# Two expert routings: the gate's products taken from the unnormalized rows, with mean and inverse root applied behind them

## What was changed

In both routings TensorE turns `xr`, the rows as they are, without waiting for the norm. The product of a row with the gate is multiplied by the row's inverse root afterwards, and mean times root times the sum of each gate column is subtracted; the column sums come from a product with ones. In the second routing the gate is first multiplied by gamma on ScalarE (and by beta, for the constant part), `xn` is stored without gamma and beta in one pass instead of two, and the second experts apply both when they take the turned rows out of PSUM, in two instructions instead of one copy. ScalarE's root in the second routing moves behind the third group's copies. The normalized rows are written and stored as before.

```diff
--- before.py
+++ after.py
@@ -1583,6 +1583,8 @@
 
 def route_first(nc, g, ahead_in):
 
     with stage(nc) as (ctx, sem):
         sb = lambda n, s, d: ctx.enter_context(nc.sbuf_tensor(unique(n), s, d))
         ps = lambda n: ctx.enter_context(nc.psum_tensor(unique(n), [128, 512], F32))
@@ -1602,7 +1604,8 @@
         logits, a, b = sb("logits_r", [P, T, NE], F32), sb("a_r", [P, T, NE], F32), sb("b_r", [P, T, NE], F32)
         hot, totals = sb("hot_r", [P, T, NE], F32), sb("totals_r", [P, 2, T, NE], F32)
         top, total, place, kept = (sb(f"{k}_r", [P, T], F32) for k in ("top", "total", "place", "kept"))
-        where = sb("where_r", [P, T], F32)
+        where, gate_sum = sb("where_r", [P, T], F32), sb("gate_sum_r", [P, NE], F32)
+        gate_summed = sem("gate_summed_r")
         psum = [ps(f"p_r{k}") for k in range(4)]
         p_gate, p_count, p_total, p_by_gate = ps("p_gate"), ps("p_count"), ps("p_total"), ps("p_by_gate")
         by_gate = sb("by_gate_r", [NE, N], F32)
@@ -1668,7 +1671,11 @@
 
             @block.tensor
             def _(pe):
-                pe.wait_ge(w_in, 32)
+                def sum_gate():
+                    pe.wait_ge(w_in, 32)
+                    for f in range(F):
+                        mm = nc.tensor.matmul(p_total[0:P, 0:NE], g.ones[:, 0:P], gate[:, f, :], start=(f == 0), stop=(f == F - 1))
+                    mm.then_inc(gate_summed, 1)
 
                 def turn_back(q):
                     pe.wait_ge(gate_read, q + 1)
@@ -1683,6 +1690,8 @@
                     t0, k = QUADS[q]
                     if q >= 1:
                         pe.wait_ge(gate_read, q)
+                    else:
+                        sum_gate()
                     for f in range(F):
                         mm = nc.tensor.matmul(p_by_gate[0:NE, 0:k * P], gate[:, f, :], xT[:, f, t0 * P:(t0 + k) * P],
                                               start=(f == 0), stop=(f == F - 1))
@@ -1690,7 +1699,7 @@
                     if q >= 1:
                         turn_back(q - 1)
 
-                turn_tiles(nc, pe, xn, D, psum, g.ident, turn_read, turned, rows_done, T, gate_quad)
+                turn_tiles(nc, pe, g.xr, D, psum, g.ident, turn_read, turned, then=gate_quad)
                 turn_back(len(QUADS) - 1)
                 pe.wait_ge(hot_ready, 1)
                 pe.wait_ge(consts, 6)
@@ -1706,14 +1715,20 @@
             @block.vector
             def _(dve):
                 step = Step(dve, dve_step)
-                bc = lambda v: v[:, :, None].to_broadcast([P, T, NE])
+                bc = lambda v: v[:, 0:T, None].to_broadcast([P, T, NE])
                 layer_norm(nc, dve, step, g.xr, xn, stats, small, rows_done, var_ready, root_done, measured=True)
+                V = nc.vector
+                mean, rstd = small[:, 0, :], small[:, 1, :]
+                dve.wait_ge(w_in, 32)
+                dve.wait_ge(gate_summed, 1)
+                step(V.tensor_copy(gate_sum[:], p_total[0:P, 0:NE]))
+                step(V.tensor_tensor(where[:], mean, rstd, ALU.mult))
+                step(V.tensor_tensor(b[:], bc(where), gate_sum[:, None, :].to_broadcast([P, T, NE]), ALU.mult))
+                step(V.tensor_tensor(b[:], gate_b[:, None, :].to_broadcast([P, T, NE]), b[:], ALU.subtract))
                 dve.wait_ge(gated, len(QUADS))
-                dve.wait_ge(w_in, 32)
                 dve.wait_ge(consts, 6)
-                V = nc.vector
-                step(V.tensor_tensor(logits[:], p_gate[0:P, 0:T * NE].rearrange("p (t e) -> p t e", e=NE),
-                                     gate_b[:, None, :].to_broadcast([P, T, NE]), ALU.add))
+                step(V.tensor_tensor(logits[:], p_gate[0:P, 0:T * NE].rearrange("p (t e) -> p t e", e=NE), bc(rstd), ALU.mult))
+                step(V.tensor_tensor(logits[:], logits[:], b[:], ALU.add))
                 step(V.tensor_reduce(top[:], logits[:], AX.X, ALU.max))
                 V.tensor_tensor(a[:], logits[:], bc(top), ALU.subtract).then_inc(exp_asked, 1)
 
@@ -2304,6 +2319,8 @@
 
 
 
     with stage(nc) as (ctx, sem):
         sb = lambda n, s, d: ctx.enter_context(nc.sbuf_tensor(unique(n), s, d))
         ps = lambda n: ctx.enter_context(nc.psum_tensor(unique(n), [128, 512], F32))
@@ -2319,7 +2336,9 @@
         token, second = sb("token_z", [P, NT], F32), sb("second_z", [P, NT], F32)
         part, rest = sb("part_z", [P, 2, T], F32), sb("rest_z", [P, 2, T], F32)
         stats, small = sb("stats_z", [P, T, 6], F32), sb("small_z", [P, 4, T], F32)
-        gb = sb("gb_z", [P, 2, D], F32)
+        wide_wr, by_column = sb("wide_wr_z", [128, F, 2, NE], F32), sb("by_column_z", [P, 2, NE], F32)
+        offsets = sb("offsets_z", [P, T, NE], F32)
+        wide_ready, summed = sem("wide_ready_z"), sem("summed_z")
         wr, br = sb("wr_z", [128, F, NE], F32), sb("br_z", [P, NE], F32)
         rev, tri = sb("rev_z", [P, NE], F32), sb("tri_z", [P, P], F32)
         number = sb("number_z", [P, NT], F32)
@@ -2337,14 +2356,15 @@
         dve_step, turned, turn_read = sem("dve_step_z"), sem("turned_z"), sem("turn_read_z")
         consts, gated, asked, answered = sem("consts_z"), sem("gated_z"), sem("asked_z"), sem("answered_z")
         picked, counted, marked, listed = sem("picked_z"), sem("counted_z"), sem("marked_z"), sem("listed_z")
-        xn_out, halfway = sem("xn_out_z"), sem("halfway")
+        xn_out = sem("xn_out_z")
         NQ = len(QUADS)
 
         with nc.Block() as block:
             @block.sync
             def _(sp):
                 for k, v in enumerate((g.L1_ffn_gamma, g.L1_ffn_beta)):
-                    sp.dma_start(gb[:, k, :], v[None, :].to_broadcast([P, D])).then_inc(gamma_in, 16)
+                    for f in range(F):
+                        sp.dma_start(g.norm_cols[:, k, f:f + 1], v[f * 128:(f + 1) * 128, None]).then_inc(gamma_in, 16)
                 sp.dma_start(wr[:], g.L1_ffn_Wr.rearrange("(f i) e -> i f e", i=128)).then_inc(wr_in, 16)
                 sp.dma_start(br[:], g.L1_ffn_br[None, :].to_broadcast([P, NE])).then_inc(wr_in, 16)
                 for e in range(NE):
@@ -2375,7 +2395,12 @@
 
             @block.scalar
             def _(act):
-                root(nc, act, small[:, 1, :], small[:, 3, :], var_ready, root_done)
+                act.wait_ge(gamma_in, 64)
+                act.wait_ge(wr_in, 32)
+                for f in range(F):
+                    for k in range(2):
+                        nc.scalar.activation(wide_wr[:, f, k, :], wr[:, f, :], ACT.Copy,
+                                             scale=g.norm_cols[:, k, f:f + 1]).then_inc(wide_ready, 1)
 
                 def take_gate(q):
                     t0, k = QUADS[q]
@@ -2388,6 +2413,8 @@
                         act.wait_ge(turned, n + 1)
                         nc.scalar.copy(xT[:, f, t0 * P:(t0 + k) * P], bank[n % 4][:, 0:k * P]).then_inc(turn_read, 1)
                         n += 1
+                    if q == 2:
+                        root(nc, act, small[:, 1, :], small[:, 3, :], var_ready, root_done)
                     if q >= 1:
                         take_gate(q - 1)
                 take_gate(len(QUADS) - 1)
@@ -2396,7 +2423,11 @@
 
             @block.tensor
             def _(pe):
-                pe.wait_ge(wr_in, 32)
+                def sum_columns():
+                    for f in range(F):
+                        mm = nc.tensor.matmul(bank[7][0:P, 0:2 * NE], g.ones[:, 0:P], wide_wr[:, f].rearrange("p k e -> p (k e)"),
+                                              start=(f == 0), stop=(f == F - 1))
+                    mm.then_inc(summed, 1)
 
                 def turn_back(q):
                     pe.wait_ge(gate_read, q + 1)
@@ -2411,14 +2442,17 @@
                     t0, k = QUADS[q]
                     if q >= 1:
                         pe.wait_ge(gate_read, q)
+                    else:
+                        pe.wait_ge(wide_ready, 2 * F)
+                        sum_columns()
                     for f in range(F):
-                        mm = nc.tensor.matmul(bank[6][0:NE, 0:k * P], wr[:, f, :], xT[:, f, t0 * P:(t0 + k) * P],
+                        mm = nc.tensor.matmul(bank[6][0:NE, 0:k * P], wide_wr[:, f, 0, :], xT[:, f, t0 * P:(t0 + k) * P],
                                               start=(f == 0), stop=(f == F - 1))
                     mm.then_inc(gate_done, 1)
                     if q >= 1:
                         turn_back(q - 1)
 
-                turn_tiles(nc, pe, xn, D, bank[0:4], g.ident, turn_read, turned, rows_done, T, gate_quad)
+                turn_tiles(nc, pe, g.xr, D, bank[0:4], g.ident, turn_read, turned, then=gate_quad)
                 turn_back(len(QUADS) - 1)
                 pe.wait_ge(picked, 1)
                 pe.wait_ge(consts, 6)
@@ -2438,12 +2472,19 @@
                 V = nc.vector
                 bc = lambda v: v[:, :, None].to_broadcast([P, T, NE])
                 per_expert = lambda b: b[0:P, 0:T * NE].rearrange("p (t e) -> p t e", e=NE)
```

(19 more changed lines are left out.)

## The program it belongs to

```python
def _layernorm(x, axis=-1, eps=1e-05):
    m = jnp.mean(x, axis=axis, keepdims=True)
    v = jnp.var(x, axis=axis, keepdims=True)
    return (x - m) / jnp.sqrt(v + eps)
...
# first expert layer: top 1 of 8, each expert takes at most C = ceil(1.25 * T / 8) rows
logits = x @ gate_w + gate_b            # x = _layernorm(nodes)
probs = jax.nn.softmax(logits, axis=-1)
idx = jnp.argmax(probs, axis=-1)
...
# second expert layer: top 2 of 8; its input x = _layernorm(nodes) is normalized once more
xn = (x - mu) * jax.lax.rsqrt(var + EPS) * gamma + beta
logits = jnp.einsum('bsd,de->bse', xn, Wr) + br
top_vals, top_idx = jax.lax.top_k(logits, K)
...
h = jax.nn.gelu(jnp.einsum('bsd,dh->bsh', xn, W1[e]) + b1[e], approximate=False)
y_e = jnp.einsum('bsh,hd->bsd', h, W2[e]) + b2[e]
```

## Where the time went without the edit

| What | Value |
|---|---|
| Time, median of 3 (lowest to highest) | 2031.44 us (2030.98 to 2035.49) |
| Profiled execution, its own time / its span | 2032.29 us / 2030.6 us |
| Busy share of the span: PE, DVE, ACT, POOL | 84%, 47%, 25%, 17% |
| Granted TensorE clock, mean | 0.925 of full speed |
| First routing, 696 to 735 us: PE busy, DVE busy, granted clock, DMA share | 26.99 us, 16.58 us, 0.82, 0.68 |
| Second routing up to its logits, 1634 to 1678 us: the same | 23.76 us, 30.71 us, 0.71, 0.91 |
| Second logits: begin, and VectorE's idle time for PE before them | 1677.94 us, 9.68 us |
| Second experts, 1717 to 1985 us: PE busy, DVE busy, granted clock | 249.71 us, 86.00 us, 0.99 |

### Its profile

The page is one execution under the profiler, slowest core; times in us unless marked ns, Lnnn a source line. Parts: engine busy times, 40 slices in busy tenths (PEclk is TensorE's granted clock), DMA queues, the critical chain, the costliest instruction groups (busy, mean ns, idle before and its releaser), DMA issues. The chain is left out here.

```text
span 2030.6 us, 31139 instructions
## 1 busy us (share of the span) xinstructions
PE 1711.1 (84%) x10397; PEld 1185.9 (58%) x10397; DVE 946.0 (47%) x2151; ACT 514.2 (25%) x1213; POOL 347.5 (17%) x441
## 2 busy tenths in 40 slices
PE   3889999966898758999679999999999743999990
PEld 2668999966898625666434445555444322656660
DVE  7988899966675642544450001010100375333334
ACT  3437888862110121112120000000000120222220
POOL 0002333320000004232200000000000001555550
PEclk8899999987898878999889999999999866999995
DMA  4113444440015143336265534435655070222217
GB/s 83 39 54 118 138 139 139 138 135 7 16 51 129 38 134 93 108 95 165 55 158 147 154 93 111 116 107 143 179 147 154 4 241 24 53 55 59 57 46 190
DMA packets 118816, 208.71 MB, mean 103 GB/s; under 512 B 31795, under 2 KB 94796, under 8 KB 118325
## 3 DMA queue, kind: packets, MB, share of 16 engines
q1 hardware_dynamic: 90123, 178.33, 31.5%
q0 software_dynamic: 25056, 23.92, 4.5%
q10 hardware_dynamic: 3524, 5.00, 0.7%
HBM read 141.34 MB, written 68.19 MB: 103 GB/s over the span
## 5 line engine op out<-in xcount | busy, mean ns | idle before, releaser
L2162 PE MATMUL bank_w<-strips_w,room_w 125*128 125x500 f32 (+1 forms) x700 | 266.8, 542 | 29.9 <-DVE room_w L2209 27.9
L2162 PE MATMUL bank_w<-strips_w,later_w 125*128 125x500 f32 (+1 forms) x700 | 264.1, 538 | 3.1 <-DVE aggT_w L2216 1.6
L2162 PEld LDWEIGHTS bank_w<-strips_w,room_w 125*128 125x128 f32 x700 | 127.3, 192 | 171.6 <-issue 142.8
L2162 PEld LDWEIGHTS bank_w<-strips_w,later_w 125*128 125x128 f32 x700 | 126.0, 190 | 141.6 <-issue 139.7
L826 DVE TENSOR_TENSOR hot_b<-hot_b,marks 125x1512 bf16<-125x1512 bf16 (+1 forms) x175 | 150.9, 862 | 23.1 <-DVE hot_b L819 0.5
L920 PE MATMUL p_cw<-hot_b 125*125 125x252 bf16 x625 | 151.6, 278 | 5.9 <-ACT h L875 1.2
L855 POOL COPY degs_now<-marks 125x16 bf16 (+3 forms) x175 | 92.9, 531 | 339.6 <-PE p_cw L923 189.0
L923 PE MATMUL p_cw<-hot_b 125*125 125x126 bf16 x1250 | 150.4, 220 | 0.0
L923 PEld LDWEIGHTS p_cw<-hot_b 125*125 125x125 bf16 x1250 | 145.1, 138 | 0.0
L2651 ACT ACTIVATE hidT_v<-p_h_v,b_v 128x125 f32<-128x125 f32 x232 | 65.7, 366 | 190.0 <-PE p_h_v L2610 190.0
L1912 PE MATMUL p_out_f<-w_first,hid_f 128*125 128x256 f32 x512 | 112.6, 381 | 0.8 <-ACT hid_f L1929 0.8
(11 more groups left out here) (433 smaller groups left out, 2685.2 us busy)
## 6 DMA issues: line engine op xcount, KB each, us to landing
strips_w<-weights_dram SPq DMA_DIRECT2D x50, 875.0 KB
strips_w<-weights_dram SPq DMA_DIRECT2D x50, 492.2 KB
weights_dram<-h SPq DMA_DIRECT2D x100, 218.8 KB
w_first<-in_L_ffn_w_dram SPq DMA_DIRECT2D x16, 1024.0 KB
weights_dram<-h SPq DMA_DIRECT2D x75, 164.1 KB
w_all<-in_L_ffn_W_dram SPq DMA_DIRECT2D x16, 512.0 KB
y_u<-results_dram SPq DMA_DIRECT2D x10, 560.0 KB
strips_w<-weights_dram SPq DMA_DIRECT2D x50, 101.6 KB
```

Of the source, the lines that this page charges most:

```text
L2162: mm = nc.tensor.matmul(bank[2 * c + f][:, 0:k * P], rows[:, s, f * 128:(f + 1) * 128], strips[:, n % RING, lo:lo + k * P], start=(s == 0) ...
```

## Forecast, written ahead of the run

Both routings were taken as bound, up to their logits, by the TensorE and ScalarE chain over seven groups, which waited for VectorE's normalizing. 5.3 + 11.6 - 0.3 = 16.6 us gave 2014.8 us, range 2010.5 to 2019 us.

## Measured

The edit saved 1.2% of the run time.

| | before | after |
|---|---|---|
| Median (lowest to highest) | 2031.29 us (2030.98 to 2035.49) | 2006.60 us (2006.27 to 2007.25) |
| Profiled execution, its own time / its span | 2032.29 / 2030.6 us | 2006.45 / 2004.7 us |

The ratio of the times is 0.9877, with a 95% interval of 0.9863 to 0.9892: 24.7 us faster, where 16.6 us were forecast.

The account below looks back on a forecast made before the run.

Parts of the forecast that it names:

- First routing: Up to the first routing's logits: turning begins with the stage, logits about 5.7 us earlier, less 0.4 us: 5.3 us.
- Second routing: Up to the second routing's logits: second product near 1649.4 instead of 1661.35, 12 us earlier, less 0.4 us: 11.6 us.
- the small loads: Second routing: the last goes out at about 1638.4, a like load took 3.5 us, so scaling begins near 1642.
- The experts' two instructions in place of one copy: Second experts: VectorE gets 0.13 us more for each of 58 tiles; 0.3 us allowed as loss.
- The way to a slower kernel: Second experts' path: two scaled instructions cost 0.5 us more a tile, 29 us for 58 tiles, 2043.5 us; slower 0.02.
- The sum: Whole kernel: both routings' gains less the experts' allowance, 5.3 + 11.6 - 0.3 = 16.6 us, giving 2014.8 us.

## Review

### Why the prediction fell short

The kernel became 24.7 us faster, where 16.6 us were forecast, and 20.9 us at most. The main cause is the one that was forecast: the chain of turning, copying and gate product no longer waits for the norm. From the first DMA issue of its stage the first routing has its logits 5.6 us earlier net (after 23.60 us instead of 29.58, less 0.40 us for an added step), the second 11.6 us (30.08 instead of 42.06, less 0.40). On the chip the first routing changed alone was worth 6.9 us (4.5 to 9.3), and the second alone, with buffers where they lay before, 10.2 us (7.5 to 12.6). The second cause was not forecast: the place of buffers in SBUF, 5 to 7 us.

**First routing, forecast at 5.3 us: right.** The first sixteen turnings were taken at 3.56 us; they took 3.57. From their end to the second product the forecast had about 3.7 us, and it was 3.50 (704.46 to 707.96): the first product, put at 3.1 us, took 1.99, but the waits ahead of it and behind it took 1.5 us (0.57 and 0.94) where the forecast left 0.6. Two errors nearly cancelled here, by luck. Behind the logits, where the forecast had nothing, the new first routing is about 1 us further ahead by the time the second opens.

**Second routing, forecast at 11.6 us: right, the small loads included.** Scaling was expected about 6.1 us after the stage opens, from 3.5 us for a like load of single columns; it began 6.2 us after it (1627.83 to 1634.04). The second product came 13.6 us after the opening (1627.83 to 1641.42), against 25.5 us before (1635.88 to 1661.35), so 11.9 us earlier where 12 were expected.

**The experts' two instructions in place of one copy, forecast at 0.3 us: right in what they cost the loop, wrong in their size.** They took 0.30 us more a tile than the copy (103.32 - 86.00 us of VectorE busy over 58 tiles), not the 0.13 estimated, for which no row stood; but the product waited 0.9 us for them instead of 0.6 in all. With one copy in their place the ratio to the kernel before was 0.9888, not to be told from 0.9877 with them. The way to a slower kernel, 0.5 us a tile on the path, did not come about: VectorE is busy 103.32 of the loop's 262.40 us and waits 165.1 us for TensorE.

**The sum, 5.3 + 11.6 - 0.3 = 16.6 us: the step that failed.** It was made of instructions alone and put at nothing, without a reason, what the change does to the place of buffers: a newly reserved 16-byte array shifted every buffer behind it by 32 bytes. With that array reserved in the kernel before and nothing else changed, it was 7.1 us faster (ratio 0.9965, 0.9951 to 0.9979); with 32 bytes more reserved, so that the buffers were again 32 over a multiple of 64, it was as before (1.0001, 0.9991 to 1.0010). Taking the shift back from the kernel with the second routing alone cost 4.7 us. So 5 to 7 us of the 24.7 us are the place of buffers in SBUF, and the change's arithmetic has no part in them. With them the sum is 22 to 24 us.

Where these microseconds lie: loads into buffers at a multiple of 64 bytes took less time. In the last stage the 1 KB packets of the loads took 57.9 to 61.9 ns in the mean of each of the five profiles with such buffers, 65.2 to 67.8 in the five others; the DMA engines' busy share was 0.86 to 0.88 against 0.92 or 0.93, and the stage 45.7 us in the mean against 47.9. In the second experts' loop TensorE's weight loads wait for the gathered rows 57.0 us before and 51.8 us after, and on each of three chips this wait and the loop were shorter with the buffers at a multiple of 64, the loop by 3.8, 1.5 and 3.0 us. The gathers' own packets did not show it, and their median landing hardly (4.1 or 4.2 us against 4.1 to 4.3), so for the loop the wait is shown and what makes it shorter is not.

What stays open: why the first routing's gain grows by about 1 us behind its logits, and why the change of the first routing, worth 6.9 us by itself, was worth 11.0 us on top of the second. The shifted start is also a multiple of 128, 256 and 512, so the runs show that 32 bytes matter and a shift of 64 doesn't, but not which multiple is wanted. Which of the shifted buffers (gathered rows, results, weights, last loads) counts for how much was not tried apart.

### What to carry to other kernels

A scale and shift that only the result needs can be put behind a product, so that a chain of engines starts with its stage; its gain is read well from how much earlier its second product can stand, with the small loads that it newly waits for. When a diff reserves or frees buffers, list where the buffers behind them start before and after: a start at a multiple of 64 bytes (here also of 512) instead of 32 over one was worth 0.35% with not one instruction changed. To price the arithmetic of such a change, compare with a kernel whose buffers lie the same.

### What the runs showed of the hardware

Loads into buffers that start 32 bytes over a multiple of 64 keep the DMA engines busy longer for the same bytes: 65.2 to 67.8 ns for a packet of 1 KB in the last stage, against 57.9 to 61.9 ns at a multiple of 64, and a busy share of 0.92 against 0.88 at the same 245 GB/s in one pair of runs. The Trainium skill (DMA: Bandwidth & Descriptors, section "How a descriptor splits into AXI transactions") states that a descriptor which doesn't start at a multiple of 256 bytes has its first transaction start at the boundary below, and that the bytes before its start still cost beats; it gives this for reads. By an estimate from that page of the Trainium skill, if it held for the side that is written, a row of 1 KB would be 4 transactions from a multiple of 256 bytes and 5 from either shifted start, with 7 more beats from 224 over (the kernel before) and 1 more from 32 over (the array and 32 bytes reserved). These two took the same time (ratio 1.0001; packets of 67.0 and 67.8 ns), which goes with the count of transactions and not with that of beats. That it is this mechanism at all no run here shows.

The time of one kernel differs from chip to chip: the kernel before took 2031.29, 2026.60 and 2030.09 us on three, up to 4.7 us apart, which is as much as a part of this change. The packets of gathers and scatters took 215 to 219 ns on the second and 224 to 228 ns on the others. So every kernel was set against the kernel before on its own chip, and numbers expected from one chip's absolute time missed on another.
